# Scatters of routed rows issued step by step beside the next attention round, instead of in a row

## The diff under test

Before each of the 16 scatters of batches 0 to 2, GpSimd now waits for a named step of the round that runs beside them. Scatter 0 goes at once, 1 to 4 with steps of the attend pass (its scores, then its last PV product), 5 to 15 with steps of the rest of the round. For batch 2 the round has no projections and no scores for maxima, so other steps stand in, and three scatters (8, 12 and 15) have no wait of their own. The scatters, their order and their data are the same; those of batch 3 are untouched.

```diff
+            def beside(b, n):
+                c = b + 1
+                it = b + 2
+                more = it < B
+                if n == 1:
+                    pool.wait_ge(p_s2, 12 * c + 7)
+                elif n == 2:
+                    pool.wait_ge(p_s2, 12 * c + 10)
+                elif n == 3:
+                    pool.wait_ge(p_s2, 12 * c + 12)
+                elif n == 4:
+                    pool.wait_ge(p_pv, 4 * c + 4)
+                elif n == 5:
+                    pool.wait_ge(p_attq, TPB * c + TPB)
+                elif n == 6 and more:
+                    pool.wait_ge(p_s1, 12 * it + 2)
+                elif n == 6:
+                    pool.wait_ge(p_attT, it)
+                elif n == 7:
+                    pool.wait_ge(p_o, it)
+                elif n == 8 and more:
+                    pool.wait_ge(p_s1, 12 * it + 5)
+                elif n == 9:
+                    pool.wait_ge(v_x2, it)
+                elif n == 10 and more:
+                    pool.wait_ge(v_max, 12 * it + 4)
+                elif n == 10:
+                    pool.wait_ge(v_h2, it)
+                elif n == 11 and more:
+                    pool.wait_ge(p_s1, 12 * it + 6)
+                elif n == 11:
+                    pool.wait_ge(p_h2T, it)
+                elif n == 12 and more:
+                    pool.wait_ge(v_max, 12 * it + 6)
+                elif n == 13:
+                    pool.wait_ge(p_log, it)
+                elif n == 14:
+                    pool.wait_ge(v_sel, it)
+                elif n == 15 and more:
+                    pool.wait_ge(v_max, 12 * it + 10)
+
             def scatter(b):
...
                     for k in range(K):
+                        if b < B - 1:
+                            beside(b, K * t + k)
                         pool.indirect_dma_start(
```

## The computation

```python
h = _layernorm(x) * (1 + ca) + sa
x = x + ga * attention(h)              # 16 heads of 16, rope, causal
h = _layernorm(x) * (1 + cb) + sb
logits = h @ router_weight.T           # 64 experts
topw, topi = top_k(softmax(logits), 8) # topw normalised
pos = running count of the expert's tokens - 1
xe = zeros(64, 128, 256).at[topi, pos].set(h, mode='drop')
ye = (silu(g) * u) @ down_proj         # g, u = split(xe @ gate_up_proj)
x = x + gb * sum over the 8 picks of topw * ye[topi, pos]   # 0 beyond capacity
```

## Baseline

| | before |
|---|---|
| median of 3 runs | 403.71 us (399.14 to 405.45) |
| profiled execution, its own time | 402.67 us |
| its span in the trace | 400.8 us |
| PE / DVE / ACT / POOL busy | 282.2 / 208.3 / 142.6 / 176.9 us |
| scatters of batches 0 to 2 on POOL (48) | 48.6 us, 1013 ns each |
| scatters of batch 3 on POOL (16) | 15.6 us, 972 ns each |
| granted TensorE clock, mean | 0.839 of full speed |

### One profiled run, no edit

One profiled execution on the slowest core, in us unless ns is written; L12 is line 12 of the kernel. 1 busy time (PEld: TensorE's weight loads), 2 busy tenths in 40 slices (PEclk: granted clock), 3 DMA queues, 4 the chain that ended last, 5 costly groups with the idle time before them and its releaser, 6 DMA issues.

```text
span 400.8 us, 6790 instructions
## 1 busy us (share of the span) xinstructions
PE 282.2 (70%) x1825; PEld 188.9 (47%) x1825; DVE 208.3 (52%) x602; ACT 142.6 (36%) x408; POOL 176.9 (44%) x167
## 2 busy tenths in 40 slices
PE   8798999992699815989238610998789889997100
PEld 3344575561455504556114210777677677775000
DVE  3487887980279611772003620346565665565167
ACT  3144483180421623314121110455555456554000
POOL 5500000077300772005730176087888888888600
PEclk9899999998699955969655555899999999999555
DMA  5930999999990121001210057999999999876793
GB/s 170 350 103 2 289 333 348 383 254 325 314 225 8 67 100 49 2 0 46 101 66 0 11 171 219 246 286 224 233 214 236 210 207 156 141 109 76 153 333 108
DMA packets 67550, 68.78 MB, mean 172 GB/s; under 512 B 5489, under 2 KB 64166, under 8 KB 67528
## 3 DMA queue, kind: packets, MB, share of 16 engines
q1 hardware_dynamic: 55240, 52.09, 44.5%
q0 software_dynamic: 12288, 16.42, 21.8%
HBM read 37.77 MB, written 31.21 MB: 172 GB/s over the span
## 4 chain that ended last, share of the span: by engine, by line
PE 36%; DMA 17%; issue 13%; DVE 11%; another core or an unknown queue 9%; ACT 6%; POOL 5%; SPq 1%; DVEq 0%; POOLq 0%; ACTq 0%
DMA sum<-stage 15%; PE bank L659 6%; PE bank L700 6%; POOL slot_rows L463 3%; PE bank L806 3%; PE bank L776 2%; PE bank L733 2%; POOL sum L478 2%; DVE stage L1250 2%; PE bank L774 2%; ACT arena L525 2%; PE bank L760 2%; DMA arena<-sum 2%; DVE arena L1266 2%
## 5 line engine op out<-in xcount | busy, mean ns | idle before, releaser
L478 POOL DMA_INDIRECT sum<-stage x64 | 98.7, 1543 | 29.4 <-issue 14.1
L1250 DVE TENSOR_SCALAR stage<-bank,stage 128x256 f32<-128x256 f32 x64 | 34.7, 543 | 41.2 <-DMA sum<-stage 39.5
L463 POOL DMA_INDIRECT slot_rows<-stage x48 | 48.6, 1013 | 15.5 <-issue 15.5
L455 POOL COPY stage<-slot_idx 128x16 uint32<-128x16 uint32 x3 | 0.6, 196 | 119.6 <-DMA sum<-zero_row 62.8
L927 PE MATMUL bank<-arena,stage 128*128 (+1 forms) x256 | 53.2, 330 | 0.0
L659 PE MATMUL bank<-onesb 128*128 128x512 bf16 x105 | 33.3, 463 | 17.7 <-DMA slot_rows<-rows,slot_idx 16.6
L941 PE MATMUL bank<-arena,stage 96*128 (+1 forms) x128 | 42.3, 412 | 0.8 <-DVE stage L1250 0.8
L927 PEld LDWEIGHTS bank<-arena,stage 128*128 128x128 f32 x256 | 40.4, 191 | 1.1 <-ACT stage L625 0.4
L625 ACT ACTIVATE stage<-bank 128x256 f32<-128x256 f32 x64 | 24.5, 383 | 41.7 <-PE bank L918 28.7
L525 ACT ACTIVATE arena<-bank 128x512 f32<-128x512 f32 x48 | 27.0, 598 | 26.0 <-remote 17.5
L760 PE MATMUL bank<-arena 128*32 128x256 f32 (+1 forms) x256 | 16.9, 380 | 25.1 <-issue 21.6
(11 more groups left out here) (142 smaller groups left out, 503.7 us busy)
## 6 DMA issues: line engine op xcount, KB each, us to landing
slot_rows<-zero_row SPq DMA_DIRECT2D x8, 1040.0 KB, 13.8
stage<-slot_rows SPq DMA_DIRECT2D x64, 130.0 KB
arena<-in_gate_up SPq DMA_DIRECT2D x10, 768.0 KB
sum<-zero_row SPq DMA_DIRECT2D x4, 1152.0 KB, 12.2
arena<-in_gate_up SPq DMA_DIRECT2D x24, 192.0 KB
arena<-sum SPq DMA_DIRECT2D x16, 256.0 KB, 5.4
arena<-in_down SPq DMA_DIRECT2D x5, 768.0 KB
arena<-in_down SPq DMA_DIRECT2D x12, 192.0 KB
```

Source lines behind the costliest of these rows:

```text
L463: pool.indirect_dma_start(slot_rows, bass.IndirectOffsetOnAxis(ap=idx[:, t, k:k + 1], axis=0), src[:, t, :], None, bounds_check=SLOTS - 1, ...
L478: pool.indirect_dma_start(sums[a], bass.IndirectOffsetOnAxis(ap=meta[:, j, 2:3].bitcast(U32), axis=0), ye[:, j % NACC, :], None, bounds_ch ...
L1250: V.tensor_scalar(ye[:, q % NACC, :], bank[6 + q % 2][:, 0:H], gatew[:, q:q + 1], meta[:, q, 1:2], ALU.mult, ALU.mult).then_inc(v_ye, 1)
```

## On the chip

New time over old: 0.884, so faster.

The changed kernel takes 356.19 us (median of 4 runs, 353.98 to 357.42) against 403.38 us for the kernel before beside it (399.14 to 405.45): a ratio of 0.884, 95% interval 0.880 to 0.889. It is 11.6% faster. The forecast was 372 us, with a range of 359 to 388: the direction was right, the gain was 47 us instead of 32. Every ratio is to the kernel before as run beside the kernel in question.

A forecast was written before the change was run, and what follows sets the result against it. The prediction took the kernel to be bound, where the change acts, by pauses of the other engines during scatter bursts, not by GpSimd or DMA bandwidth. 403.7 - 34.6 + 2.5 = 371.6 us; predicted 372 us, range 359 to 388.

The forecast's parts named there:

- the rounds beside a row of scatters pay 52.6 us for it: Rounds 2 and 3 and the last attend pass: excess of 16.3, 18.3 and 18.0 us over the stages without scatters.
- the cause is instruction supply starving behind the scatters' descriptors: During a scatter burst: the engines' instruction supply starves until the burst is over, giving pauses of up to 9 us.
- a stalled engine must stop the scatters that stall it: Scatters beside the rounds: each goes only when the round has moved on, so a pause lasts about one scatter (1.28 us) and landing.
- some four pauses of 1 to 2 us a round remain, 18 us in all: Rounds beside spaced scatters: 6 us of excess left in each, so 34.6 of the 52.6 us are saved.
- batch 2's last scatters push back the last batch by about 2.5 us: Start of batch 3: its scatters wait for batch 2's last two, 2.6 us plus landing, so some 2.5 us later.
- each scatter might stall the engines for its own length wherever it stands, with 406 us: Strongest rival, all 48 scatters: stalls only move, nothing is saved, the late tail makes 406 us; slower overall given 0.03.

## Review

### Why the gain was larger than predicted

**The main cause.** While GpSimd issues indirect scatters one right after another, every 1.28 us, the semaphore increments of TensorE reach the engines that wait for them late: the latest ones in the three rows of 16 came 13.7, 13.6 and 16.8 us after their work was done. DVE and ACT, then TensorE itself, stand still for most of the row's later part, and the last of the late increments is there within 3 us of the row's end. In the kernel before, 16 transposes of TensorE ended by 94.0 us and both engines that read them started at 106.5 us, just after the row's last scatter (103.28 + 0.97). Three such rows made two rounds of 34 us into 50.3 and 52.3 us and an attend pass of 11.5 us into 29.5. The change lets a scatter go every 1.9 us on average over batch 0 and every 1.8 over batch 1, with some pairs still 1.28 us apart, and rounds 2 and 3 fall to 34.6 and 34.7 us, the attend pass to 12.0. In the changed kernel an increment is at most 1.6 us late in round 2 (due at 89.84, there at 91.48). That is the whole gain: 50.8 us saved, less 2.8 us at the end of the attention phase and 2.7 us elsewhere, is the 45.3 us by which the span shrank.

**That the rounds beside a row of scatters pay 52.6 us for it: right.** With these 48 scatters left out altogether the rounds took 34.0, 33.8 and 35.3 us and the kernel 349.2 us, 54 us less than before. The comparison of a round with scatters to the round without, in one trace, measured the prize well. (The 181.53 us that the forecast took for a copy of ACT is the start of a PE group; the copy starts at 181.57, and the sizes stay as they are.)

**That the cause is instruction supply starving behind the scatters' descriptors: wrong.** Both traces have nearly the same 22 and 21 instruction packets on the queues q8 and q14, and the 16 us around the first pause hold one of them, of 8 KB. What is missing is TensorE's increments: ACT's news for TensorE, at 100.68 us, is acted on at 100.73 in the midst of the pause, while TensorE's for DVE takes from 92.7 to 106.5. The Trainium skill, "Runtime: NRT & Kernel Launch", section "Instruction fetch mechanics", says that instructions come in blocks of 16 KiB over a DMA queue of the sequencer's own, mostly hidden. The trace of the kernel before agrees on the size for q8, whose 11 packets are of 16,384 bytes each, while the instruction packets of q14 during the span are of 8,192; no run here measures what a fetch costs.

**That a stalled engine must stop the scatters that stall it: not needed.** With a blind space between the scatters of batches 0 and 1 (2.13 us from one to the next) and no wait on any step, the two rounds took 35.2 and 33.8 us, as good as with the steps. With all 16 in a row from the end of the attend pass on, so outside that pass, they took 47.4 and 46.2 us. So the space does it, and neither the feedback nor the place.

**That some four pauses of 1 to 2 us a round remain, 18 us in all: this is the term that was mis-sized.** It measured 0.6 and 0.8 us in the rounds and 0.5 us in the last attend pass (12.0 against 11.5), under 2 us together. The 16 us between 18 and 2 make up the 15.4 us by which the forecast of 371.6 us missed. The estimate took each pause as one scatter and its landing. In fact lateness builds up over an unbroken row: with the scatters in fours, the rounds lost 4.6 and 3.2 us, in sixteens 16.3 and 18.3, with a space after each (2.13 us from one to the next) almost nothing. I had only long pauses to look at and cut them down in proportion, where the gap removes the backlog that made them.

**That batch 2's last scatters push back the last batch by about 2.5 us: right in kind.** From the last attend copy to the first scatter of batch 3 it takes 20.4 us instead of 17.6, 2.8 more. The slots were ready at 176.9 us, and GpSimd came at 181.3, after scatter 15 (178.0) and its landing: 4.4 us, where it took 0.9 with GpSimd waiting (227.75 to 228.64 before). So GpSimd held the batch up by some 3.5 us, about half of the 6.9 us that still lie between the changed kernel and the one without those scatters. But it was not held by the steps of the last two scatters, as the forecast had it: the picks were there at 175.1, and scatter 14 went at 176.7 as the fourth of five in a row from 172.9 on.

**That each scatter might stall the engines for its own length wherever it stands, with 406 us: refuted** by the changed kernel itself; the same 48 scatters take the same 48.6 us of GpSimd and cost the rounds under 2 us.

**What stays open.** With almost every row dropped by the bound, 16 scatters moved 0.01 MB and the rounds still took 51.9 and 53.1 us (405.2 us in all), so the data is not to blame. Nor do the scatters' completions start the lateness: TensorE's increments were already 1.0 to 1.4 us late from 87.5 to 89.1 us, while the first packet of any scatter started only at 90.4, and they were on time (0.01 us) at 109.2, when GpSimd had stopped issuing and packets of scatters still ran. By what path GpSimd's issuing holds them up is not shown, nor whether completions add to it later in a row. It is also open what makes the additions of the expert phase harmless, which GpSimd issues in long rows at 1.85 us each. The 2.0 us that the expert phase got longer are unexplained.

### What to carry to other kernels

Do not issue a long row of such indirect DMAs from GpSimd, one every 1.28 us, beside work that hands over from TensorE to other engines. Space them: 1.8 to 2.1 us from one to the next were enough here, by steps of that work or by a small copy. Finish them before the next thing that needs GpSimd: with 2.55 us between them the kernel took 389.2 us, 33 us more than the changed one, all lost at the end. When several engines stand still at once on "remote", find the last thing that each waits for: here both led to one producer that had long been done, and its record of semaphore increments showed it. And where a trace holds the same stage with and without the suspect, their difference is a good size for the prize, but not for what a partial cure leaves.

### What the runs showed of the hardware

Of the three engines TensorE's increments alone are late in a row of scatters. ACT's, of 100.68 us, is acted on within 0.05 us in the first row; in the second DVE's, due at 142.38, arrives 0.01 us later, while TensorE's due at 136.83 arrives at 143.67. The Trainium skill, "TensorE: Matmul & The Clock Gate", section "The cost: per-tile semaphore tail", says that increments on completed matmuls are written one after another, about 26 ns each. No run here measures that figure. Beside a row of scatters such an increment took 13.7 us (92.7 to 106.46), some 500 times as long, and here the measurement decides.

The lateness needs no data: 768 packets with 0.01 MB did as much as full rows. It begins before any packet of a scatter has run. And it costs clock as well. The windows view of the kernel before, in the three pauses (stretch: length, busy us of PE, PEld, DVE, ACT and POOL with counts, granted clock, DMA share, GB/s):

```profile
92.00:105.00 13.00, 4.76 (x43) 3.72 (x36) 0.00 (x0) 1.08 (x2) 9.51 (x10) 0.74 1.08 331
139.00:154.00 15.00, 2.51 (x27) 1.22 (x25) 1.42 (x2) 3.42 (x6) 11.10 (x12) 0.59 0.28 99
191.00:206.00 15.00, 2.84 (x18) 1.55 (x22) 0.00 (x0) 1.47 (x3) 10.70 (x11) 0.56 0.29 106
```

The same view of the kernel after, over most of rounds 2 and 3:

```profile
84.00:112.00 28.00, 26.76 (x243) 17.43 (x236) 21.90 (x51) 14.20 (x28) 14.75 (x15) 1.00 1.10 272
120.00:148.00 28.00, 24.06 (x222) 15.43 (x219) 20.85 (x48) 11.89 (x24) 15.98 (x16) 1.00 0.24 80
```

DVE does nothing in the first and the third of these stretches, PE works for 4.8, 2.5 and 2.8 us, and the granted clock falls to 0.74, 0.59 and 0.56 of 2.4 GHz on average, a mix of its two levels, 1.2 and 2.4 GHz; after the change it stays at 2.4 GHz with 15 and 16 scatters beside it.
